# Re-ordered instruction lists, three chunks' first feed-forward steps on another engine, and deeper transfer buffers in a fused attention and feed-forward kernel

**Profiler page.** One profiled execution on the slowest core, in us unless ns is written; L12 is line 12 of the kernel. 1 busy time (PEld: TensorE's weight loads), 2 busy tenths in 40 slices (PEclk: granted clock), 3 DMA queues, 4 the chain that ended last, 5 costly groups with the idle time before them and its releaser, 6 DMA issues.

```text
span 1465.2 us, 36834 instructions; the slowest of 8 cores (1453.9 to 1465.2 us)
## 1 busy us (share of the span) xinstructions
PE 1383.9 (94%) x11200; PEld 778.2 (53%) x11296; DVE 1160.9 (79%) x1373; ACT 1106.4 (76%) x1814; POOL 216.1 (15%) x404
## 2 busy tenths in 40 slices
PE   3799999998999999999999999988999999999997
PEld 2466445665656656566566666533444444444443
DVE  3586647897888998989989999169898888888851
ACT  4686338897988898888988888887777777777710
POOL 3323100110111111111111010122220000000011
PEclk9899999999999999999999999999999999999998
DMA  9854300144343252532301210156866566566574
GB/s 230 216 173 78 74 1 17 28 70 74 56 85 70 56 102 42 99 70 56 74 13 42 70 60 17 31 173 194 256 204 196 183 197 192 184 200 184 176 221 145
DMA packets 85047, 168.91 MB, mean 115 GB/s; under 512 B 29520, under 2 KB 33520, under 8 KB 84080
## 3 DMA queue, kind: packets, MB, share of 16 engines
q1 hardware_dynamic: 66448, 105.61, 25.7%
q0 software_dynamic: 18416, 60.96, 18.5%
HBM read 154.30 MB, written 35.65 MB: 130 GB/s over the span
## 4 chain that ended last, share of the span: by engine, by line
PE 81%; DMA 7%; issue 4%; DVE 3%; ACT 3%; POOL 0%; SPq 0%; DVEq 0%; ACTq 0%; POOLq 0%
PE ps L1094 15%; PE ps L1172 15%; PE ps L1276 14%; PE ps L1242 13%; PE ps L1223 8%; PE ps L1081 5%; DMA ka<-kstage 5%; PE ps L1074 3%; DMA xts<-xt 2%; PE ps L1057 2%; PE ps L1049 1%; PE ps L1260 1%; PE ps L1097 1%; PE ps L1113 1%; PE ps L1176 1%
## 5 line engine op out<-in xcount | busy, mean ns | idle before, releaser
L1374 ACT ACTIVATE et<-ps 128x512 bf16<-128x512 f32 x1088 | 578.9, 603 | 80.8 <-PE ps L1223 62.7
L1501 DVE TENSOR_REDUCE mx<-ps 128x1 f32<-128x1024 f32 x448 | 528.2, 1217 | 75.2 <-PE ps L1172 67.7
L1094 PE MATMUL ps<-qh,ka 115*128 115x512 bf16 (+3 forms) x1280 | 387.4, 347 | 3.8 <-ACT kstage L1377 2.7
L1172 PE MATMUL ps<-ka,qh 112*128 112x512 bf16 (+1 forms) x1152 | 327.5, 367 | 12.6 <-DMA ka<-kstage 8.7
L1223 PEld LDWEIGHTS ps<-va,et 128*128 128x128 bf16 x4352 | 205.1, 97 | 73.9 <-issue 11.5
L1242 PE MATMUL ps<-xnTq,wq_sb 128*128 128x512 bf16 x998 | 241.3, 380 | 1.5 <-ACT et L1374 0.2
L1223 PE MATMUL ps<-va,et 128*128 128x65 bf16 x4352 | 234.2, 193 | 1.7 <-ACT et L1374 0.4
L1094 PEld LDWEIGHTS ps<-qh,ka 115*128 115x128 bf16 x1280 | 121.3, 97 | 138.2 <-issue 78.7
L1242 PEld LDWEIGHTS ps<-xnTq,wq_sb 128*128 128x128 bf16 x1024 | 99.1, 98 | 117.3 <-issue 1.9
L1401 ACT ACTIVATE t<-ps,b1t 128x512 f32<-128x512 f32 x122 | 82.3, 678 | 90.5 <-PE ps L1242 90.5
L1427 ACT ACTIVATE g<-t,biases 128x1024 f32<-128x1024 f32 x128 | 145.4, 1137 | 3.4 <-DVE hq L1615 3.0
(11 more groups left out here) (116 smaller groups left out, 1463.3 us busy)
## 6 DMA issues: line engine op xcount, KB each, us to landing
wq_sb<-w1bf SPq DMA_DIRECT2D x128, 256.0 KB, 3.7
w2c<-w2bf SPq DMA_DIRECT2D x128, 256.0 KB, 3.5
xtile<-xb SPq DMA_DIRECT2D x24, 512.0 KB, 6.0
w1bf<-w POOLq DMA_DIRECT2D x8, 1024.0 KB, 11.3
w2bf<-w POOLq DMA_DIRECT2D x8, 1024.0 KB, 9.5
xts<-xt POOLq DMA_DIRECT2D x32, 256.0 KB, 4.9
rsd<-os POOLq DMA_DIRECT2D x32, 256.0 KB, 4.0
rl<-rsd POOLq DMA_DIRECT2D x32, 256.0 KB, 4.4
```

The costliest lines, as they stand in the source:

```text
L1094: ins = e.matmul(bank[:, at:at + w], KA[h % 4][0:115, kt * 128:(kt + 1) * 128], QH[h % 3][0:115, q0:q0 + w], start=True, stop=not own)
L1172: ins = e.matmul(bank[:, m:m + wd], QH[hd % 3][0:112, oi * 128:(oi + 1) * 128], KA[hd % 4][0:112, at + m - pos:at + m - pos + wd], start=T ...
L1374: e.activation(weights(U)[:, 0:w], bank[:, 0:w], AF.Exp, scale=SCALE96).then_inc(s_taken, 1)
L1501: return e.reduce_max(MX[:, row_of(oi), at:at + 1], bank, axis=AX.X)
```

**Starting point.**

| what | value |
|---|---|
| device time, median of 3 runs | 1473.12 us (1472.02 to 1581.94) |
| the profiled execution: its time, its span | 1466.7 us, 1465.2 us |
| TensorE matmul busy | 1383.9 us (94%) |
| VectorE busy | 1160.9 us (79%) |
| ScalarE busy | 1106.4 us (76%) |
| GpSimd busy | 216.1 us (15%) |
| chain that ended last, TensorE's share | 81% |
| first 60 us: TensorE busy | 28.52 us |
| 60 to 160 us: TensorE busy | 94.59 us |
| 160 to 900 us: TensorE busy | 721.35 us |
| 1100 to 1350 us: TensorE busy | 248.79 us |

**Task.**

```python
x = L0_attn_x                                  # (4, 4096, 1024) float32
xn = layernorm(x)
# attention: 16 heads of 64, plus 32 rotary columns
q = concat(xn @ Wq, rope(xn @ Wqr)); latent = xn @ Wkvd          # latent: 256
k = concat(latent @ Wku, rope(xn @ Wkr)); v = latent @ Wvu
scores = where(causal, q k^T / sqrt(96), -inf); m = max(scores)
attn = exp(scores - m) / (sum(exp(scores - m)) + exp(lobo_log))
y = (attn v) @ Wo
# feed-forward: 1024 -> 4096 -> 1024, all rounded to multiples of 1/256
h = round256(xn @ w1 + b1)
h = round256(gelu as linear interpolation between 33 points of [-4, 4])
out = x + y + round256(h @ w2 + b2)
```

**Change tried.** The list scheduler gets new biases and a slack of 0.2 us on scores and maxima once 80 score units have been placed, the first loads come in another order, and the key and value projections of the first head are placed from unit 12 on. VectorE adds the rounding constant while it evacuates the first six hidden blocks; for chunks 0 and 1 it also computes the segment and the offset within the last head, which ScalarE and VectorE did after it. The first three rounding steps of ScalarE fall away. The output projection's columns 4 and 5 no longer come ahead of the first later hidden block but between hidden blocks, and the second product trails by two more. Residual, partial-sum and result tiles have four buffers each in place of two, and SyncE issues the last two result transfers.

```diff
--- before.py
+++ after.py
@@ -87,7 +87,7 @@
         if U == 0 or units[U - 1][0] != h:
             first = U
             todo = [(("key", "value")[h % 2], h // 2 + 1, i) for i in range(8)] if h < H - 2 else []
-        begin = 14 if h == 0 else 0
+        begin = 12 if h == 0 else 0
         if todo and U - first >= begin + 4 * todo[0][2] + (16 - begin // 2) * (todo[0][2] > 3):
             out.append(todo.pop(0))
         out.append(("st", U))
@@ -141,8 +141,8 @@
 PASSAGE = ("tr", "lat", "q", "key", "value", "query", "st")
-LOADS = ((('idn', 0), 0), (('kvd', 0), 0), (('kr', 0), 0), (('qr', 0), 1),
-         (('csk', 0), 3), (('ku', 0), 4), (('csk', 1), 4), (('cs', 0), 5),
+LOADS = ((('idn', 0), 0), (('kvd', 0), 0), (('csk', 0), 0), (('qr', 0), 1),
+         (('ku', 0), 3), (('kr', 0), 4), (('csk', 1), 4), (('cs', 0), 5),
          (('tile', 0), 5), (('wq', 0), 5), (('far', 0), 6), (('const', 0), 6),
          (('csk', 2), 8), (('vu', 0), 9), (('cs', 1), 11), (('csk', 3), 12),
          (('cs', 2), 12), (('csk', 4), 14), (('csk', 5), 15), (('csk', 6), 22),
@@ -346,25 +346,25 @@
         first_known()
         options = []
-        def offer(engine, queue, need, lead):
+        def offer(engine, queue, need, lead, slack=0.0):
             if queue:
                 ready = known(need)
                 if ready is not None:
-                    start = max(free[engine], ready)
+                    start = max(free[engine], ready + slack)
                     options.append((start + lead, len(options), start, engine, queue))
         due = 40 + 8 * (28 - len(late)) < scored
         ahead = len(order["ring"]) / 36 - scored / 68
-        ring_lead = 0.12 if ahead >= 1.5 else 0.06 if scored else 0.3
+        ring_lead = 0.1 if ahead >= 1.55 else 0.06 if scored else 0.3
         late_lead = -0.5 if due else 0.06 if scored else 0.5
-        for queue, lead in ((tiles, 0.0), (slabs, 0.1), (heads, -0.01), (rings, ring_lead),
+        for queue, lead in ((tiles, 0.0), (slabs, 0.0), (heads, -0.01), (rings, ring_lead),
                             (pair0, 0.28), (streams, 0.08),
-                            (ropes, 0.12 if not tiles else 0.12),
-                            (pvs, 0.08), (late, late_lead), (hidden, 0.1)):
+                            (ropes, 0.14 if not tiles else 0.12),
+                            (pvs, 0.08), (late, late_lead), (hidden, 0.08)):
             if queue:
-                offer("pe", queue, pe_needs(queue[0]), lead)
+                offer("pe", queue, pe_needs(queue[0]), lead, 0.0 if scored < 80 else 0 if queue is pvs else 0.2 if queue is streams else 0.2 if queue is rings else 0.0)
         if std:
             offer("act", std, [("aggr", std[0][1])], 0.02)
         if scale:
@@ -484,7 +484,7 @@
                     rows.append(("rows",) + q[1:])
             else:
                 took = {"stats": 1.21, "aggr": 0.13, "recip": 0.1, "bias": 0.1, "add": 0.1, "inv": 0.1,
-                        "ev": 0.61}[q[0]]
+                        "ev": 0.61 + 2.4 * (q in (("ev", 1), ("ev", 3)))}[q[0]]
                 free["dve"] = start + took
                 seen[q] = start + took + 0.2
                 if q[0] == "add":
@@ -579,13 +579,14 @@
     s_ytr, s_wf, s_c = sem("ytr"), sem("wf"), sem("ctab")
     s_w1 = [sem(f"w1l{i}") for i in range(6)]
     s_w2 = [sem(f"w2l{i}") for i in range(6)]
-    s_wo, s_xt, s_rl = sem("wol"), [sem("xt0"), sem("xt1")], [sem("rl0"), sem("rl1")]
-    s_rs, s_os = [sem("rs0"), sem("rs1")], [sem("os0"), sem("os1")]
+    s_wo, s_xt, s_rl = sem("wol"), [sem(f"xt{i}") for i in range(4)], [sem(f"rl{i}") for i in range(4)]
+    s_rs, s_os = [sem(f"rs{i}") for i in range(4)], [sem(f"os{i}") for i in range(4)]
     s_vh = sem("vh")
     s_hmm, s_f, s_g, s_hq = sem("hmm"), sem("fev"), sem("gel"), sem("hq")
     s_rnd, s_seg, s_v3, s_v4, s_v5, s_v6 = (sem("rnd"), sem("seg"), sem("v3"), sem("v4"),
                                             sem("v5"), sem("v6"))
-    s_out, s_oev, s_oa, s_b1 = sem("outm"), sem("oev"), sem("oa"), sem("b1")
+    s_out, s_oev, s_oa, s_b1, s_last = (sem("outm"), sem("oev"), sem("oa"), sem("b1"),
+                                        sem("last"))
     def sb(stack, name, shape, dt):
         return stack.enter_context(nc.sbuf_tensor(name, shape, dt))
@@ -643,11 +644,11 @@
         G1 = sb(f, "g1", [128, 2, 1024], F32)
         W2C = sb(f, "w2c", [128, 6, 8, 128], BF16)
         HQ0 = sb(f, "hq0", [128, 32, 512], BF16)
-        sb(f, "under_w1c", [128, 13000], BF16)
-        XT = sb(f, "xts", [128, 2, 512], F32)
-        RL = sb(f, "rl", [128, 2, 512], F32)
+        XT = sb(f, "xts", [128, 4, 512], F32)
         OT = sb(f, "ot", [128, 512], F32)
-        OS = sb(f, "os", [128, 2, 512], F32)
+        sb(f, "under_w1c", [128, 7280], BF16)
+        RL = sb(f, "rl", [128, 4, 512], F32)
+        OS = sb(f, "os", [128, 4, 512], F32)
     KA = [KA01[:, 0, :], KA01[:, 1, :], KA23[:, 0, :], KA23[:, 1, :]]
     QH = [QH01[:, 0, :], QH01[:, 1, :], QH2[:]]
     VA, YT = [VA0[:], VA1[:]], [YT0[:], YT1[:]]
@@ -835,6 +836,12 @@
                 if tg < 4:
                     load_w1(tg, j)
                 load_w2(tg - 1, j)
+        for n in range(30, 32):
+            blk, ft = n // 8, n % 8
+            e.wait_ge(s_oev, 32 + n + 1)
+            e.dma_start(out=outd[ft * 128:(ft + 1) * 128, blk * 512:(blk + 1) * 512],
+                        in_=OS[:, n % 4, :]).then_inc(s_last, 16)
+        e.wait_ge(s_last, 32)
     def pool_program(e):
@@ -1012,35 +1019,35 @@
         def load_xt(n):
             blk, ft = n // 8, n % 8
-            e.dma_start(out=XT[:, n % 2, :], in_=xtd[ft * 128:(ft + 1) * 128,
+            e.dma_start(out=XT[:, n % 4, :], in_=xtd[ft * 128:(ft + 1) * 128,
                                                      blk * 512:(blk + 1) * 512]
-                        ).then_inc(s_xt[n % 2], 16)
+                        ).then_inc(s_xt[n % 4], 16)
         def load_rs(n):
-            e.dma_start(out=RL[:, n % 2, :], in_=rsd[n * 128:(n + 1) * 128, :]
-                        ).then_inc(s_rl[n % 2], 16)
-
-        load_xt(0)
-        load_xt(1)
+            e.dma_start(out=RL[:, n % 4, :], in_=rsd[n * 128:(n + 1) * 128, :]
+                        ).then_inc(s_rl[n % 4], 16)
+
+        for n in range(4):
+            load_xt(n)
         for n in range(32):
             e.wait_ge(s_oev, n + 1)
-            e.dma_start(out=rsd[n * 128:(n + 1) * 128, :], in_=OS[:, n % 2, :]
-                        ).then_inc(s_rs[n % 2], 16)
-            if n + 2 < 32:
-                load_xt(n + 2)
-        for i in range(2):
-            e.wait_ge(s_rs[i], 256)
-        load_rs(0)
-        load_rs(1)
-        for n in range(32):
+            e.dma_start(out=rsd[n * 128:(n + 1) * 128, :], in_=OS[:, n % 4, :]
+                        ).then_inc(s_rs[n % 4], 16)
+            if n + 4 < 32:
+                load_xt(n + 4)
+        for i in range(4):
+            e.wait_ge(s_rs[i], 128)
+        for n in range(4):
+            load_rs(n)
+        for n in range(30):
             blk, ft = n // 8, n % 8
             e.wait_ge(s_oev, 32 + n + 1)
             e.dma_start(out=outd[ft * 128:(ft + 1) * 128, blk * 512:(blk + 1) * 512],
-                        in_=OS[:, n % 2, :]).then_inc(s_os[n % 2], 16)
-            if n + 2 < 32:
-                load_rs(n + 2)
-        for i in range(2):
-            e.wait_ge(s_os[i], 256)
+                        in_=OS[:, n % 4, :]).then_inc(s_os[n % 4], 16)
+            if n + 4 < 32:
+                load_rs(n + 4)
+        for i in range(4):
+            e.wait_ge(s_os[i], 16 * len(range(i, 30, 4)))
     def pe_program(e):
@@ -1292,15 +1299,13 @@
             heads_out(n, range(7))
         for n in range(4):
             heads_out(n, range(7, 8))
-        for n in range(4, HIDDEN - 4):
-            heads_out(n)
-        for n in range(HIDDEN, 164):
+        for n in range(HIDDEN, 166):
             if n < 128:
                 hidden(n // 32, n % 32)
-            if n < 36:
-                heads_out(n - 4)
-            else:
-                second((n - 36) // 32, (n - 36) % 32)
+            if n < 38:
+                heads_out(n - 6)
+            else:
+                second((n - 38) // 32, (n - 38) % 32)
     def act_program(e):
@@ -1408,9 +1413,10 @@
                          ).then_inc(s_rnd, 1)
         def segment(k):
-            e.wait_ge(s_rnd, k + 1)
-            if k == 0:
-                e.wait_ge(s_pass, AT_PASS["key", 7, 7] + 1)
+            if k == 2:
+                e.wait_ge(s_f, 6)
+            else:
+                e.wait_ge(s_rnd, k - 2)
             if k >= 2:
                 e.wait_ge(s_g, 2 * k - 2)
                 e.wait_ge(s_v3, k - 1)
@@ -1432,11 +1438,11 @@
                 evacuate(k)
             if k >= 1:
                 gelu(k - 1, 0)
-            if k < 64:
+            if 3 <= k < 64:
                 rounded(k)
             if k >= 1:
                 gelu(k - 1, 1)
-            if k < 64:
```

(55 more changed lines are left out.)

**Effect.** Slower: a run takes 34.2% more time than it did.

| | kernel before | changed kernel |
|---|---|---|
| device time, median | 1472.57 us | 2079.05 us (lowest 1967.23 us) |
| ratio of the two, undisturbed runs | | 1.342, 95% interval 1.329 to 1.355 |
| core 4: span, granted TensorE clock | 1465.2 us, 0.989 | 1956.2 us, 0.882 |

The change makes the kernel 34% slower. In four of its six runs, the profiled one among them, cores of one die or of both ran at a still lower clock and took longer, so the ratio leaves these runs out, and both traces are read on core 4, whose clock was not among the lower ones.

What follows compares the result with a forecast made beforehand. TensorE was taken to set the time, with only its idle and half-speed stretches to win: 6.7 + 1 + 1 + 3 + 1, about 12.5 us, gave 1460.5 us, range 1450 to 1471 us, chance 0.93 for within 2%.

Steps and rivals of the forecast that it cites:

- the feed-forward part behind the first 40 us: Feed-forward part after its start: TensorE's matmuls were said to fill nearly all of it; no gain or loss counted.
- the weights of hidden block 10: After the last head: sent only from 965.21 us, landing near 969, so TensorE's 3.9 us idle mostly stays; 1 us won.
- The strongest way to a slower time: Attention part: keys asked for sooner, all seven later head pairs wait 5.1 us; 1488 us; chance 0.03 for over 2% slower.
- Transition: Last attention sum to first second-layer matmul: residual additions come sooner, idle time and slow clock shrink; 7.7 us won.
- the second gap: TensorE idle 4.4 us between 990 and 995 us, waiting for residual additions; it and its slow clock vanish, 6.7 us won.
- five ScalarE passes: After the last head: passes of 1.15 us fall away before the third chunk is through; residuals come 3.5 to 6 us sooner.
- Attention part: Attention part and start: new lists act on TensorE's idle time; 3 us won, plus 1 us in the first 60 us.
- the 19.6 us: Attention part: TensorE's idle time on which the new lists act, 8.7 us of it waits for key transfers; 3 us won.
- Tail: Kernel's end, TensorE idle about 10.6 us: SyncE in GpSimd's place and deeper buffers save 1 us.

**Why the prediction was wrong.**

**The cause of the slowdown.** Letting the second-layer product trail the hidden blocks by 38 steps instead of 36 took away all of the lead with which SyncE sends the first-layer weights. Done alone in the kernel before, this took 2023.9 us against 1472.7; done by 37 steps, 1519.9 us; and the changed kernel, with nothing altered but SyncE sending each second-layer tile two places later, took 1428.2 us (called "with the weights sent ahead" below). SyncE works through one list, and a second-layer tile that waits for its buffer holds back the first-layer tile behind it. With the product 36 behind, a first-layer tile was sent while two hidden blocks still came before its own; with 38 behind none did, so TensorE stood idle for the whole transfer. It waited 89 times for weights, 340.9 us in all on core 4.

**The clock came on top.** From the first second-layer matmul to the last, the changed kernel took 536 us more on core 4 (915.4 against 379.2 us), of which 341 us are waits. Most of the rest is matmuls at half clock: on average one was busy for 346 ns there (583.2 us in the 1685 recorded from 1040 to 1950 us) and 236 ns before (402.5 us in 1705, from 1078 to 1455 us), and the difference of 110 ns over 1685 of them is 185 us. The granted clock was 0.73 there and 1.00 before. One hidden block right behind a wait of 3.67 us was busy for 3.57 us, where a block is busy for 1.89 us at full clock. That agrees with the Trainium skill, "TensorE: Matmul & The Clock Gate", Part 1, by which an idle array falls to 1.2 GHz and sustained work brings it back to 2.4. The clock was a consequence, not a cause: without the waits it is 0.998 on the same core.

**The step that failed.** The prediction took the feed-forward part behind the first 40 us as full and untouched, and gave the longer trail of the second-layer product no term at all. That term, measured alone, is 551 us (2023.9 against 1472.7 us). The prediction followed the new order of TensorE for that engine's own waits, down to the weights of hidden block 10, the first block after the heads, but never asked who else waits for the second-layer steps that now come two steps later. That is SyncE's second-layer transfer, at a line that the diff does not touch. The strongest way to a slower time was put in the key transfers, 1488 us; on core 4 of the changed kernel TensorE's 8.7 us of waits for them are gone.

**The gains it did count.** They are real, and with the weights sent ahead they sum to 50.6 us on core 4 (1465.2 to 1414.6 us), where 12.5 had been forecast (its terms add up to 12.7). Core 4 was the last of the eight cores before; the median of the eight spans falls by 40 us (1460.4 to 1420.0), the kernel's time by 45.

| part | forecast | measured on core 4, with the weights sent ahead |
|---|---|---|
| attention part, and start | 4 us | 33.5 us (last attention sum starts at 924.5, was 958.0) |
| from there to the first second-layer matmul | 7.7 us | 6.2 us (111.0 against 117.2), with two hidden blocks more in it; 9.7 us with their 3.5 us counted |
| from there to VectorE's last result | 0 | 4.4 us, of which 3.5 are those two blocks |
| from there to the end | 1 us | 6.5 us (2.4 against 8.9) |

- Transition, from the last attention sum to the first second-layer matmul: near in size, but the mechanism is not borne out. The prediction let the second gap vanish because five ScalarE passes fall away and the residual additions come 3.5 to 6 us sooner. Only two of the five stood ahead of the first gelu, at 962.14 us, and the first residual addition starts 9.0 us behind the last attention sum in place of 10.9, so 1.9 us sooner (0 to 2.1 us on the eight cores). The waits for residual additions, 8.7 us between 955 and 1010 us before, are indeed 0.8 us with the weights sent ahead. But they are 0.8 us also in the kernel before with only TensorE's loop changed, where all five passes still run and the first addition starts 10.9 us behind the last sum as before. There the projection columns come between hidden blocks, and one new wait of 5.8 us for ScalarE's evacuation of a hidden block also gives the additions time. That wait is gone on all eight cores in the whole change with the weights sent ahead. The steps moved to VectorE are the likely reason, but no run has them alone, so the shares of the loop's order, of VectorE's part and of the four buffers stay open; that the size came out near was in part luck. A short wait for hidden block 10's weights remains, as forecast (2.1 us, and 4.3 us in the changed kernel). With only the new lists the residual waits are 15.1 us in nine waits, so the gain is not the lists'.
- Attention part: mis-sized by a factor of six to eight. The last attention sum comes 33.5 us sooner on core 4, which was the latest of the eight there before, and 25.3 us sooner by the median of the cores (952.1 to 926.8 us); the forecast was 4 us. The prediction took the 19.6 us between TensorE's busy time and its window as the most that the lists could act on; part of even that is only matmul records missing from the trace (8104 matmuls beside 8147 weight loads). But the new lists alone took 28 us off the kernel (1444.8 against 1472.7 us) and brought the median of the last attention sums from 952.1 to 929.0 us. The rest of the gain was in short stalls that the busy time of the matmuls, whose ends are modelled, does not show as idle: with the new lists the same 11296 matmuls are busy for some 18 us less, more weight loads fit into 100 us (1079 before, 1141 after, from 560 to 660 us), and the idle time before the weight loads of the scores with keys in rows falls from 74.7 to 8.5 us. The Trainium skill, "Trainium Kernel Development and Optimization", section Performance Expectations, says that matmul busy time is a bad metric for how close a kernel is to its roofline and that the busy share of the weight loads is a good one. The traces agree with the first statement. With the second they agree only in part: from 160 to 900 us on core 4 that share rose from 59.8 to 60.9% with the new lists, by 1.9%, while the weight loads done rose from 7508 to 7820, by 4.2%, so their number showed the gain more fully than their busy share.
- Tail: mis-sized. Between VectorE's last result and the end of the span 8.9 us pass with GpSimd sending it, 2.4 us with SyncE. GpSimd starts the transfer 0.6 us after the result is there and is busy with it for 0.54 us; most of the difference comes after the data have moved, which they have by about 1459 us, 6 us before the end, with GpSimd, and by about 1414 us, less than 1 us before the end, with SyncE. No run changes the sending engine alone; with the new lists alone, and GpSimd sending, it is 8.9 us.

**What to carry to other kernels.**

Before moving a step of one engine, list every wait on its semaphore, also those in code that the diff leaves alone, and write down for each list of transfers how many steps lie between the sending of a tile and its use. A transfer that waited for a buffer held back everything behind it in the same list, so the lead of a prefetch was set by the slowest wait ahead of it, not by its own number of buffers (six here, in every one of these kernels). TensorE's idle time was no upper bound of what a better order could win: count the weight loads per stretch, look at the gaps before them, and compare cores before one of them is taken for the kernel. And a gap that vanishes as forecast need not have vanished for the forecast's reason; a run with one part of the change can show that.

**What the runs showed of the hardware that was not expected.**

- How steep the loss is: 36, 37 and 38 steps of trail gave 1472.7, 1519.9 and 2023.9 us. The last step costs over ten times the one before it. At 37 a hidden block still runs while the tile is under way, and 34.9 us of waits remain; at 38 none does, the waits are 3.8 us on average, and matmuls at half clock follow them.
- The time from the last result to the end of the kernel went with the engine that sends it: 8.9 us with GpSimd, 2.4 us with SyncE. These are the last lines of the timeline, kernel before (core 4, span 1465.2 us) and then the changed kernel with the weights sent ahead (core 4, span 1414.6 us):

```profile
1455.57 0.69 DVE L1639 SCALAR_TENSOR_TENSOR os<-ot,rl 128x512 f32<-128x512 f32 x1
1456.84 0.54 POOL L1038 DMA_DIRECT2D out<-os  x1 [6.36 <-DVE os L1639]
```

```profile
1411.49 0.69 DVE L1655 SCALAR_TENSOR_TENSOR os<-ot,rl 128x512 f32<-128x512 f32 x1
1412.26 0.34 SPq L843 DMA_DIRECT2D out<-os  x1
```

In the second of these kernels the median time of a result's transfer to landing was 2.8 us from GpSimd and 2.1 us from SyncE, 0.7 us of the 6.5 us by which the end is shorter. What fills the time between the landing and the end of the span on GpSimd's side stays open; no run took it apart.
